# Four-column-group products for the first ffn layer, moved behind the products with the values, in an attention and ffn kernel

## The chip, the cores and the metric

One core of a Trainium2 chip runs the whole kernel. The metric is the device time of the kernel in microseconds; the median of three runs is compared, and one more execution was taken with the hardware profiler.

## The reference

A post-norm transformer layer over 4 batches of 1024 tokens with 128 features, in fp32. The attention has 16 heads of 8 features, with a second score term from a cross product of small projections; the ffn has 512 inner features.

```
q, k, v = split(x @ Wq.T + bq), split(x @ Wk.T + bk), split(x @ Wv.T + bv)      # 16 heads of 8
q_stp = q @ Wqs.T + bqs;  cross_kv = cross(k @ Wks.T + bks, v @ Wvs.T + bvs)   # 3 wide
scores = (einsum('bhqd,bhkd->bhqk', q, k) + einsum('bhqc,bhkc->bhqk', q_stp, cross_kv)) * temp
x = layernorm(x + (softmax(scores) @ v, heads joined) @ Wo.T + bo)
x = layernorm(x + relu(x @ W1 + b1) @ W2 + b2)
```

## The kernel before

The attention of one batch is cut into 8 units: two halves of the 512 queries by four groups of four heads. A unit has 8 chunks of 128 keys, and each chunk is worked on in two steps, so a unit has 16 steps (0 to 15) and a batch 128. An even step takes the scores of heads 0 and 2 of the group, an odd step those of heads 1 and 3 (`scores`, line 416: keys on the partitions, 512 queries in the columns). Each step also takes one tile of row maxima for a unit that comes later (`max_pass`, line 433): two products into a bank of 1024 columns, which VectorE reduces (line 805). The row products use the other half of the array's rows, so a score and a row product stand in pairs in time. In an odd step TensorE then makes the product with the values of the chunk before (`values`, line 449): four products of 32 output columns, one for each head, beside one another in `pv_bank`, fp32, so each goes through the array twice.

ScalarE reads each score bank with an exponential (line 679) that writes `probs`. At the end of a unit it copies `pv_bank` to `attn` (line 685), in the order of its program behind the exponentials of the odd step in which the last chunk's product with the values stands.

What is left of the layer, projections for the next batch and the tail of a half (normalising, output projection, layernorm, ffn), is given to steps as jobs by tables: `PROJECT`, and `tail_jobs` (line 108 on), whose keys are a unit and a step. Within a step every engine works through scores, row maxima, value product and then the jobs, in the order in which they stand in its own function. `tail_jobs(half)` runs twice a batch: the first half's tail lies in units 4 to 7 of its own batch, the second half's in units 0 to 3 of the next batch; the second half of the last batch is done by `closing_steps`, where nothing else is left. So there are seven tails in the main stages, and a closing one. Of the main stages' tails the last one lies where the row maxima run out, since there is no later unit: from step 8 of that unit on steps have no row products, and there the product with the values stands ahead of the last score of the step.

The first ffn product (job "ffn1", line 557) takes 128 of the 512 inner features at a time: weights `w1` 128x128, 512 tokens in the columns, fp32, four to a tail. ScalarE reads it with a Relu into `hid` (line 669). The second product (line 572) takes it up in the unit behind.

Scores, ffn products and the other staged jobs share three PSUM banks in turn, `score_bank0` to `2`. TensorE counts what it fills and ScalarE what it has read, and each product waits until the one three places before it has been read:

```
def score_slot(key):
    n = seg.number["score", key] - 1
    wait(pe, S["score_read"], seg.base["score"] + max(n - SCORE_RING + 1, 0))
    return score_bank[n % SCORE_RING]
```

The row products have two banks of their own under the same rule, counted by VectorE.

Of the kernel before, what the change touches and what calls it, by code (L numbers as in the profile page):

```python
# [15 lines left out]
P = 128  # L16
# [15 lines left out]
VW = 32  # L32
# [81 lines left out]
def tail_jobs(half):  # L114

    jobs = {(0, 0): [("resid", half)], (0, 13): [("divide", half)], (1, 0): [("oT", half)], (1, 4): [("wo_staged", half)],
            (1, 6): [("wo_stats", half)], (1, 7): [("stats1", half)], (2, 0): [("x1T", half)],
            (3, 7): [("stats2", half)], (3, 13): [("store_out", half)]}
    for t, at in enumerate((4, 6, 8, 12)):
        jobs[0, at] = [("norm_staged", (half, t))]  # L120
    for n, at in enumerate((2, 4, 6, 8)):
        jobs[2, at] = [("ffn1", (half, n))]
    for t, at in enumerate((0, 2, 4, 6)):
        jobs[3, at] = [("ffn2_staged", (half, t))]
    return jobs
# [135 lines left out]
def build(nc, x, x_t, w, out):  # L261
# [43 lines left out]
    with ExitStack() as ctx:  # L305
# [45 lines left out]
        x1T = sb("x1T", [P, HALF], F32)  # L351
# [25 lines left out]
        def W(name, a=0, n=None, rows=slice(0, P)):  # L377
            at, width = _W[name]
            return wt[rows, at + a:at + (width if n is None else a + n)]
# [17 lines left out]
        def _(pe):  # L397
            def emit(seg):
# [55 lines left out]
                def job(kind, i):  # L454
                    if kind == "weights":
                        pe.wait_ge(S["w_first"], 16)
                        bank = score_slot((kind, i))
                        for n, (a, s, b) in enumerate((("wk", "selAC", "bk"), ("wv", "selBD", "bv"))):
                            nc.tensor.matmul(bank[:, n * CR:(n + 1) * CR], W(a), W(s), start=True, stop=True)
                            mm = nc.tensor.matmul(bank[0:CR, 2 * CR + n:2 * CR + n + 1], W(s), col(b),  # L460
                                                  start=True, stop=True)
# [22 lines left out]
                    elif kind == "kbias":  # L484

                        bank = score_slot((kind, i))
                        for half in range(2):
                            mm = nc.tensor.matmul(bank[KB_AT * half:KB_AT * half + H, :], bqs_s[0:CR, :],
                                                  half_of(cross[0:CR], half), start=True, stop=True)
                        mm.then_inc(S["score_filled"], 1)  # L490
                    elif kind == "v":
                        if seg.opening and i == 0:
                            pe.wait_ge(S["w_rest"], 16)
                        bank = by_tile(score_slot((kind, i)))
                        for t in range(HT):
                            at = i * HALF + t * P
                            mm = nc.tensor.matmul(bank[:, t, :], xT[:, at:at + P], W("wvT"), start=True, stop=True)  # L497
                        mm.then_inc(S["score_filled"], 1)
                    elif kind == "max_rows":
                        wait(pe, S["max_split"], seg.after("max_split", ("max_split", i)))  # L500
                        for hh in range(GH):
                            mm = nc.tensor.matmul(pv_bank[VW * hh:VW * (hh + 1), 0:P], max_parts[:, hh, :], ident_b[:],  # L502
                                                  start=seg.opening, stop=True, skip_group_check=True)
                        mm.then_inc(S["max_turned"], 1)
                    elif kind == "norm":
                        half, t = i
                        wait(pe, S["attn_saved"], seg.after("saved", GROUPS - 1 if half == 0 else -1))
                        bank = by_tile(row_slot((kind, i))[:])
                        for g in range(GROUPS):
                            mm = nc.tensor.transpose(bank[:, g, :], attn[:, half, g, t * P:(t + 1) * P], W("ident"))  # L510
                        mm.then_inc(S["row_filled"], 1)
                    elif kind == "norm_staged":
                        half, t = i
                        wait(pe, S["attn_saved"], seg.after("saved", GROUPS - 1 if half == 0 else -1))
                        bank = by_tile(score_slot((kind, i)))
                        for g in range(GROUPS):
                            mm = nc.tensor.transpose(bank[:, g, :], attn[:, half, g, t * P:(t + 1) * P], W("ident"))  # L517
                        mm.then_inc(S["score_filled"], 1)
                    elif kind in ("warm", "warm_on"):
                        if kind == "warm_on":  # L520
                            wait(pe, S["max_copied"], seg.after("copied", ("max_rows", 0)))
                        for _ in range(i):
                            nc.tensor.matmul(pv_bank[:], zeros[:, 0:P], zeros[:], start=True, stop=True)
                    elif kind == "oT":
                        if seg.closing:
                            wait(pe, S["row_read"], seg.after("row", ("norm", (i, HT - 1))))
                        else:
                            wait(pe, S["o_divided"], seg.after("o_tok", ("divide", i)))
                        bank = score_slot((kind, i))
                        for t in range(HT):  # L530
                            mm = nc.tensor.transpose(bank[:, t * P:(t + 1) * P], o_tok[:, t, :], W("ident"))
                        mm.then_inc(S["score_filled"], 1)
                    elif kind == "wo":
                        wait(pe, S["score_read"], seg.after("score", ("oT", i)))
                        bank = by_tile(row_slot((kind, i))[:])
                        for t in range(HT):
                            mm = nc.tensor.matmul(bank[:, t, :], oT[:, t * P:(t + 1) * P], W("woT"),
                                                  start=True, stop=True)
                        mm.then_inc(S["row_filled"], 1)
                    elif kind == "wo_staged":  # L540
                        wait(pe, S["score_read"], seg.after("score", ("oT", i)))
                        bank = by_tile(score_slot((kind, i)))
                        for t in range(HT):
                            mm = nc.tensor.matmul(bank[:, t, :], oT[:, t * P:(t + 1) * P], W("woT"),  # L544
                                                  start=True, stop=True)
                        mm.then_inc(S["score_filled"], 1)
                    elif kind == "x1T":
                        wait(pe, S["ln1_done"], seg.after("ln1", ("stats1", i)))
                        bank = score_slot((kind, i))
                        for t in range(HT):  # L550
                            mm = nc.tensor.transpose(bank[:, t * P:(t + 1) * P], x1[:, t, :], W("ident"))
                        mm.then_inc(S["score_filled"], 1)
                    elif kind == "ffn1":
                        half, c = i
                        wait(pe, S["score_read"], seg.after("score", ("x1T", half)))
                        bank = score_slot((kind, i))
                        nc.tensor.matmul(bank[:], W("w1", c * P, P), x1T[:], start=True,  # L557
                                         stop=True).then_inc(S["score_filled"], 1)
                    elif kind == "ffn2":
                        half, t = i  # L560
                        wait(pe, S["score_read"], seg.after("score", ("ffn1", (half, FC - 1))))
                        bank = row_slot((kind, i))
                        for c in range(FC):
                            mm = nc.tensor.matmul(bank[:, 0:D], hid[:, c, t * P:(t + 1) * P], W("w2", c * P, P),
                                                  start=(c == 0), stop=(c == FC - 1))
                        mm.then_inc(S["row_filled"], 1)
                    elif kind == "ffn2_staged":
                        half, t = i
                        wait(pe, S["score_read"], seg.after("score", ("ffn1", (half, FC - 1))))
                        bank = score_slot((kind, i))  # L570
                        for c in range(FC):
                            mm = nc.tensor.matmul(bank[:, 0:D], hid[:, c, t * P:(t + 1) * P], W("w2", c * P, P),  # L572
                                                  start=(c == 0), stop=(c == FC - 1))
                        mm.then_inc(S["score_filled"], 1)
# [529 lines left out]
```

## Time and profile before

| | us |
|---|---|
| median of three runs | 832.77 |
| lowest and highest | 827.49, 832.92 |
| the profiled execution | 832.3 |
| its span, first to last instruction | 830.5 |
| TensorE busy | 765.7 (92%) |
| VectorE busy | 664.1 (80%) |
| ScalarE busy | 633.8 (76%) |
| GpSimd busy | 208.2 (25%) |

Shares are means over stages that have different limits, and a matmul counts as busy until its modelled end, which overlaps the start of the next one. In the order of time the distance from one start to the next is therefore the figure to use. In the rows PE is TensorE's matmul, PEld its weight load, DVE VectorE, ACT ScalarE. Idle time stands in brackets with what ended it.

### The profile page before, as it was taken

The page shows a single profiled execution, that of the slowest core. Times are in us where ns is not written, and L with a number is a line of the kernel's source. Part 1 is how long each engine was busy: PE and PEld are TensorE (multiplying, and loading weights), DVE is VectorE, ACT ScalarE, POOL GpSimd, SP SyncE. Part 2 cuts the span into 40 slices and gives each one's busy share as a digit, 9 for nine tenths or more (in the row PEclk, how much of TensorE's full clock was granted, in tenths as well). Part 3 has the DMA queues.
Part 4 walks back from the last instruction along what each step waited for, and adds up shares of the span by engine and source line. Part 5 has one row for each costly group of instructions (what it writes and reads, how often), then busy time and mean ns, then how long its engine had stood idle before and what let it go on. Part 6 is the DMA issues. An engine that isn't in the chain of part 4 may idle for free.

```text
span 830.5 us, 15897 instructions
## 1 busy us (share of the span) xinstructions
PE 765.7 (92%) x5053; PEld 232.3 (28%) x5053; DVE 664.1 (80%) x705; ACT 633.8 (76%) x1252; POOL 208.2 (25%) x333
## 2 busy tenths in 40 slices
PE   8389999999999999999989999999999999999876
PEld 4011222232232223332222223332232223222233
DVE  7577899789889888889878888888888988898012
ACT  4004988888888997888877997888888898888751
POOL 4100120324031421533031330624031302122021
PEclk9566999999999999999999999999999999999999
DMA  3760000045132000155132000135222000000000
GB/s 110 177 145 0 4 3 4 16 98 123 23 90 46 3 2 2 29 104 132 22 81 45 3 1 3 29 77 128 38 62 49 4 2 2 28 4 3 2 26 14
DMA packets 28687, 36.10 MB, mean 43 GB/s; under 512 B 7936, under 2 KB 16896, under 8 KB 28608
## 3 DMA queue, kind: packets, MB, share of 16 engines
q1 hardware_dynamic: 28608, 35.08, 18.6%
q8 instruction: 46, 0.75, 0.4%
q14 instruction: 33, 0.27, 0.1%
HBM read 18.94 MB, written 16.12 MB: 42 GB/s over the span
## 4 chain that ended last, share of the span: by engine, by line
PE 72%; DVE 10%; ACT 9%; issue 5%; DMA 2%; SPq 1%; POOL 0%; ACTq 0%; POOLq 0%; DVEq 0%
PE pv_bank L449 28%; PE score_bank L416 25%; ACT probs L679 8%; DVE neg_max L805 6%; PE score_bank L572 4%; PE score_bank L557 4%; PE row_bank L433 3%; PE score_bank L469 2%; PE score_bank L517 1%; DMA stacked_max<-max_row 1%; PE score_bank L544 1%; PE score_bank L481 1%; PE score_bank L497 1%; PE row_bank L473 1%; PE score_bank L482 1%
## 5 line engine op out<-in xcount | busy, mean ns | idle before, releaser
L805 DVE TENSOR_REDUCE neg_max<-row_bank 128x1 f32<-128x1024 f32 x512 | 614.1, 1220 | 107.5 <-PE row_bank L433 99.3
L679 ACT ACTIVATE probs<-score_bank 128x512 f32<-128x512 f32 x1024 | 544.8, 601 | 101.7 <-PE score_bank L416 98.4
L433 PE MATMUL row_bank<-k_op,q_op 51*128 51x512 bf16 x1024 | 331.8, 396 | 23.2 <-DMA k_op<-stacked_kb 13.1
L416 PE MATMUL score_bank<-q_op,k_op 54*128 54x512 bf16 x1024 | 319.9, 385 | 25.9 <-ACT probs L679 16.5
L449 PE MATMUL pv_bank<-probs,v_cur 128*32 128x512 f32 x2048 | 275.9, 611 | 0.7 <-ACT probs L679 0.7
L416 PEld LDWEIGHTS score_bank<-q_op,k_op 54*128 54x128 bf16 x1024 | 71.5, 94 | 346.8 <-ACT probs L679 301.4
L433 PEld LDWEIGHTS row_bank<-k_op,q_op 51*128 51x128 bf16 x1024 | 70.3, 94 | 68.9 <-DVE neg_max L805 50.3
L879 POOL CAST max_parts<-neg_max 128x16 bf16<-128x16 f32 x32 | 6.3, 196 | 252.5 <-DVE neg_max L805 252.5
L449 PEld LDWEIGHTS pv_bank<-probs,v_cur 128*32 128x32 f32 x2048 | 40.5, 108 | 77.5 <-issue 56.7
L915 POOL TENSOR_TENSOR pre_ln<-y_raw,x_b 128x128 f32<-128x128 f32 x28 | 12.9, 460 | 136.5 <-ACT y_raw L660 136.5
L644 ACT ACTIVATE max_row<-pv_bank 128x128 bf16<-128x128 f32 x32 | 8.9, 277 | 43.2 <-PE pv_bank L502 42.1
L557 PE MATMUL score_bank<-x1T,wt 128*128 128x512 f32 x64 | 35.2, 640 | 0.0
L716 DVE BATCH_NORM_STATS2 stats<-pre_ln 128x6 f32<-128x128 f32 x64 | 16.6, 282 | 22.8 <-POOL pre_ln L915 22.7
L572 PE MATMUL score_bank<-wt,hid 128*128 128x128 f32 x224 | 32.3, 287 | 2.2 <-ACT probs L679 2.2
L572 PEld LDWEIGHTS score_bank<-wt,hid 128*128 128x128 f32 x224 | 27.1, 191 | 14.1 <-issue 8.5
L669 ACT ACTIVATE hid<-score_bank,wt 128x512 f32<-128x512 f32 x32 | 22.0, 687 | 5.2 <-PE score_bank L557 4.0
L893 POOL TENSOR_TENSOR v_cur<-v_next,wt 128x256 f32<-128x256 f32 x16 | 12.3, 778 | 50.6 <-ACT v_next L648 31.4
L685 ACT ACTIVATE attn<-pv_bank 128x512 f32<-128x512 f32 x32 | 19.1, 597 | 4.3 <-PE pv_bank L449 3.0
L850 POOL TENSOR_SCALAR x<-pre_ln,mean_var,rstd 128x128 f32<-128x128 f32 x28 | 21.9, 795 | 1.2 <-POOL rstd L844 1.2
L850 POOL TENSOR_SCALAR y<-pre_ln,mean_var,rstd 128x128 f32<-128x128 f32 x28 | 21.9, 795 | 1.2 <-POOL rstd L844 1.2
L921 POOL TENSOR_TENSOR resid_bo<-resid_in,wt 128x512 f32<-128x512 f32 x8 | 10.2, 1270 | 45.3 <-DMA resid_in<-x 39.8
L908 POOL TENSOR_TENSOR pre_ln<-wo_raw,resid_bo 128x512 f32<-128x512 f32 x7 | 8.9, 1271 | 42.0 <-ACT wo_raw L657 42.0
(110 smaller groups left out, 426.0 us busy)
## 6 DMA issues: line engine op xcount, KB each, us to landing
q_op<-stacked_q SPq DMA_DIRECT2D x32, 192.0 KB
k_op<-stacked_k SPq DMA_DIRECT2D x32, 192.0 KB
stacked_q<-q_parts SPq DMA_DIRECT2D x16, 192.0 KB, 3.1
stacked_k<-k_parts SPq DMA_DIRECT2D x16, 192.0 KB, 3.0
xT<-x_t SPq DMA_DIRECT2D x4, 512.0 KB, 3.9
stacked_q<-q_parts SPq DMA_DIRECT2D x16, 128.0 KB, 3.1
stacked_k<-k_parts SPq DMA_DIRECT2D x16, 128.0 KB, 3.1
resid_in<-x SPq DMA_DIRECT2D x8, 256.0 KB, 3.0
```

Source lines behind the costliest of these rows:

```text
L416: nc.tensor.matmul(bank[:], k_op[rows, 2 * g + pair, c * P:(c + 1) * P], q_op[rows, 2 * g + pair, qh * HALF:(qh + 1) * HALF], start=True, ...
L433: mm = nc.tensor.matmul(half_of(bank, kh), q_op[r:r + KB, 2 * g + pair, q0:q0 + P], half_of(k_op[r:r + KB, 2 * g + pair], kh), start=True, ...
L449: mm = nc.tensor.matmul(pv_bank[VW * hh:VW * (hh + 1), :], v_cur[:, c, GH * g + hh, :], probs[:, c % PROBS_RING, hh, :], start=(c == 0), s ...
L469: nc.tensor.matmul(bank[0:rows, :], lhs, half_of(xT, i), start=True, stop=True).then_inc(S["score_filled"], 1)
L557: nc.tensor.matmul(bank[:], W("w1", c * P, P), x1T[:], start=True, stop=True).then_inc(S["score_filled"], 1)
L572: mm = nc.tensor.matmul(bank[:, 0:D], hid[:, c, t * P:(t + 1) * P], W("w2", c * P, P), start=(c == 0), stop=(c == FC - 1))
L669: nc.scalar.activation(hid[:, i[1], :], bank[:], ACT.Relu, bias=col("b1", i[1])).then_inc(S["score_read"], 1)
L679: nc.scalar.activation(probs[:, c % PROBS_RING, hh, :], bank[:], ACT.Exp).then_inc(S["score_read"], 1)
L685: nc.scalar.activation(attn[:, qh, g, :], pv_bank[:], ACT.Identity).then_inc(S["attn_saved"], 1)
L716: last = nc.vector.bn_stats(stats[:, t, :], pre_ln[:, t, :])
L805: nc.vector.tensor_reduce(neg_max[:, unit % 2, hh, t:t + 1], bank[:], AX_X, ALU.max, negate=True).then_inc(S["row_read"], 1)
L850: last = nc.gpsimd.tensor_scalar(to[:, t, :], pre_ln[:, t, :], mean_var[:, t, 0:1], rstd[:, t:t + 1], ALU.subtract, ALU.mult)
```

## The change

The four jobs "ffn1" of a tail move from the even steps 2, 4, 6 and 8 of their unit to the odd steps 3, 5, 7 and 9, where they stand behind the product with the values. Each product of 128 inner features becomes four of 32, which go to the four column groups of the array like the products with the values; the bank and what ScalarE reads stay the same. The closing stage's four products take the same form, in their old place.

```diff
-    for n, at in enumerate((2, 4, 6, 8)):
+    for n, at in enumerate((3, 5, 7, 9)):
         jobs[2, at] = [("ffn1", (half, n))]
...
                         bank = score_slot((kind, i))
-                        nc.tensor.matmul(bank[:], W("w1", c * P, P), x1T[:], start=True,
-                                         stop=True).then_inc(S["score_filled"], 1)
+                        for j in range(P // VW):
+                            mm = nc.tensor.matmul(bank[VW * j:VW * (j + 1), :], W("w1", c * P + VW * j, VW), x1T[:],
+                                                  start=True, stop=True)
+                        mm.then_inc(S["score_filled"], 1)
```

TensorE's program before, in unit 6 of batch 0, from one product with the values to the next, with the product of step 4 in between (L416 scores, L433 row maxima, L557 first ffn product, L449 values; a number behind a bank's name says which of the banks it is):

```order
L449 MATMUL pv_bank<-probs,v_cur 32x512 x4
L416 MATMUL score_bank0<-q_op,k_op 128x512
L433 MATMUL row_bank0<-k_op,q_op 128x512
L416 MATMUL score_bank1<-q_op,k_op 128x512
L433 MATMUL row_bank0<-k_op,q_op 128x512
L557 MATMUL score_bank2<-x1T,wt 128x512
L416 MATMUL score_bank0<-q_op,k_op 128x512
L433 MATMUL row_bank1<-k_op,q_op 128x512
L416 MATMUL score_bank1<-q_op,k_op 128x512
L433 MATMUL row_bank1<-k_op,q_op 128x512
L449 MATMUL pv_bank<-probs,v_cur 32x512 x4
```

The same stretch now (the ffn product is on line 558):

```order
L449 MATMUL pv_bank<-probs,v_cur 32x512 x4
L558 MATMUL score_bank2<-x1T,wt 32x512 x4
L416 MATMUL score_bank0<-q_op,k_op 128x512
L433 MATMUL row_bank0<-k_op,q_op 128x512
L416 MATMUL score_bank1<-q_op,k_op 128x512
L433 MATMUL row_bank0<-k_op,q_op 128x512
L416 MATMUL score_bank2<-q_op,k_op 128x512
L433 MATMUL row_bank1<-k_op,q_op 128x512
L416 MATMUL score_bank0<-q_op,k_op 128x512
L433 MATMUL row_bank1<-k_op,q_op 128x512
L449 MATMUL pv_bank<-probs,v_cur 32x512 x4
```

The ffn product stood between the second and the third score; it now stands behind the product with the values, and the four scores follow one another. The fourth of them has the bank of the first, and the third that of the ffn product.

ScalarE's program before, same unit, the exponentials of steps 4 and 5 with the Relu of step 4 among them, and the first of step 6:

```order
L679 ACTIVATE probs<-score_bank0 128x512
L679 ACTIVATE probs<-score_bank1 128x512
L669 ACTIVATE hid<-score_bank2,wt 128x512
L679 ACTIVATE probs<-score_bank0 128x512
L679 ACTIVATE probs<-score_bank1 128x512
L679 ACTIVATE probs<-score_bank2 128x512
```

And now, from the exponentials of step 2 to those of step 5 (the lines are two higher):

```order
L681 ACTIVATE probs<-score_bank1 128x512
L681 ACTIVATE probs<-score_bank2 128x512
L681 ACTIVATE probs<-score_bank0 128x512
L681 ACTIVATE probs<-score_bank1 128x512
L671 ACTIVATE hid<-score_bank2,wt 128x512
L681 ACTIVATE probs<-score_bank0 128x512
L681 ACTIVATE probs<-score_bank1 128x512
L681 ACTIVATE probs<-score_bank2 128x512
L681 ACTIVATE probs<-score_bank0 128x512
```

The Relu has moved from between the exponentials of one chunk to behind all four, ahead of the next chunk's first.

## Rows read from the trace of the kernel before

**Rows 1.** The page, part 1: busy time of each engine, share of span.

```profile
PE 765.7 (92%) x5053; PEld 232.3 (28%) x5053; DVE 664.1 (80%) x705; ACT 633.8 (76%) x1252; POOL 208.2 (25%) x333
```

**Rows 2.** The page, part 4: the chain that ended last, by engine.

```profile
PE 72%; DVE 10%; ACT 9%; issue 5%; DMA 2%; SPq 1%; POOL 0%; ACTq 0%; POOLq 0%; DVEq 0%
```

**Rows 3.** The page, part 5: VectorE's and ScalarE's groups; busy, mean ns, idle before, releaser.

```profile
L805 DVE TENSOR_REDUCE neg_max<-row_bank 128x1 f32<-128x1024 f32 x512 | 614.1, 1220 | 107.5 <-PE row_bank L433 99.3
L679 ACT ACTIVATE probs<-score_bank 128x512 f32<-128x512 f32 x1024 | 544.8, 601 | 101.7 <-PE score_bank L416 98.4
...
L669 ACT ACTIVATE hid<-score_bank,wt 128x512 f32<-128x512 f32 x32 | 22.0, 687 | 5.2 <-PE score_bank L557 4.0
```

**Rows 4.** Order of time, pairs with F: start, us, engine, line, operation, idle before.

```profile
300.13 1.07 PE L449 MATMUL pv_bank<-probs,v_cur 128*32 128x512 f32 x8
...
301.13 0.39 PE L416 MATMUL score_bank<-q_op,k_op 54*128 54x512 bf16 x1
...
301.36 0.38 PE L416 MATMUL score_bank<-q_op,k_op 54*128 54x512 bf16 x1
...
301.67 1.12 PE L557 MATMUL score_bank<-x1T,wt 128*128 128x512 f32 x2
...
302.72 0.39 PE L416 MATMUL score_bank<-q_op,k_op 54*128 54x512 bf16 x1
...
302.83 0.69 ACT L669 ACTIVATE hid<-score_bank,wt 128x512 f32<-128x512 f32 x1 [0.19 <-PE score_bank L557]
...
303.26 1.06 PE L449 MATMUL pv_bank<-probs,v_cur 128*32 128x512 f32 x8
...
303.41 1.07 ACT L679 ACTIVATE probs<-score_bank 128x512 f32<-128x512 f32 x2
```

**Rows 5.** Order of time, the pair without F behind them, and its end.

```profile
307.38 0.39 PE L416 MATMUL score_bank<-q_op,k_op 54*128 54x512 bf16 x1
...
307.81 2.06 ACT L679 ACTIVATE probs<-score_bank 128x512 f32<-128x512 f32 x4 [0.19 <-PE score_bank L416]
...
308.46 0.39 PE L416 MATMUL score_bank<-q_op,k_op 54*128 54x512 bf16 x1 [0.25 <-ACT probs L679]
...
308.78 1.06 PE L449 MATMUL pv_bank<-probs,v_cur 128*32 128x512 f32 x8
...
309.66 0.24 PE L502 MATMUL pv_bank<-ident_b,max_parts 128*32 128x128 bf16 x4
```

**Rows 6.** Order of time, a pair that follows a unit's end, batch 0.

```profile
113.14 1.06 PE L449 MATMUL pv_bank<-probs,v_cur 128*32 128x512 f32 x8
...
114.13 0.39 PE L416 MATMUL score_bank<-q_op,k_op 54*128 54x512 bf16 x1
...
114.27 0.60 ACT L685 ACTIVATE attn<-pv_bank 128x512 f32<-128x512 f32 x1
...
114.76 2.06 ACT L679 ACTIVATE probs<-score_bank 128x512 f32<-128x512 f32 x4
...
115.41 0.39 PE L416 MATMUL score_bank<-q_op,k_op 54*128 54x512 bf16 x1 [0.26 <-ACT probs L679]
...
115.73 1.07 PE L449 MATMUL pv_bank<-probs,v_cur 128*32 128x512 f32 x8
```

**Rows 7.** Order of time, the closing stage: the four products of line 557.

```profile
815.51 3.69 PE L557 MATMUL score_bank<-x1T,wt 128*128 128x512 f32 x8
```

**Rows 8.** Line 557 alone: idle ahead of it (us, times), by releaser.

```profile
  ACT probs L679: 11.9, 28
```

**Rows 9.** Order of time, TensorE: the product with the values ahead of that tail's first F.

```profile
293.88 1.06 PE L449 MATMUL pv_bank<-probs,v_cur 128*32 128x512 f32 x8
```

**Rows 10.** Order of time, TensorE: the last tail's first and last product with the values.

```profile
756.50 1.07 PE L449 MATMUL pv_bank<-probs,v_cur 128*32 128x512 f32 x8
...
771.17 1.07 PE L449 MATMUL pv_bank<-probs,v_cur 128*32 128x512 f32 x8
```

## The prediction

> **What bounds the kernel now.** I read the engines' shares first, then the chain that ended last, then the groups, then the order of time in three short stretches. The shares name TensorE, busy 92% of the span [rows 1], and the chain is 72% TensorE with 9% ScalarE and 10% VectorE in it [rows 2]. But the groups warn against reading this as "TensorE alone": 512 reductions of 1.22 us and 1024 exponentials of 0.60 us keep the two readers of PSUM nearly as full [rows 3]. What ends last has to be read from the stage.
>
> I call one pair of steps (two heads' scores, then the other two, each with its row-maximum products beside it) a pair, and the scores of its four heads e0, e2, e1, e3 in program order; pv is the product with the values, F one product of the first ffn layer, hid the ScalarE instruction that reads it.
>
> In a pair with F before the change TensorE never waits [rows 4]: pv at 300.13, e0 at 301.13 (1.00 behind pv), e2 at 301.36 (0.23 later), F at 301.67 (0.31 later), e1 at 302.72 (1.05 later), pv at 303.26 (0.54 later). The period is 3.13 us, the sum of TensorE's work. ScalarE has slack there: hid begins at 302.83 and the next exponential at 303.41, 0.58 later, while TensorE works through e1, e3 and pv.
>
> In a pair without F the limit is another one [rows 5]. e0 starts at 307.38, its exponential at 307.81, and e3 only at 308.46, with an idle of 0.25 put down to the exponentials. That is the ring of three score banks: with four scores behind one another e3 is the fourth and takes the bank of e0, so it waits until the exponential of e0 has read it, which is 0.65 behind the exponential's start (307.81 to 308.46). From e3 to pv are 0.32. The period here is a loop over two engines: e0, its exponential, e3, pv, next e0. It is 0.43 + 0.65 + 0.32 + 1.00 = 2.40 us. Two reductions of 1.22 [rows 3] are just as long, so VectorE gives no room either.
>
> **What the change does in this loop.** Behind the change every pair with F has the order e0, e2, e1, e3, pv, F. F comes out of the middle of the four scores, so they follow one another as in the pair without F, and the ring makes e3 wait for the exponential of e0 again. That would be harmless if ScalarE were free when e0 is done. It isn't: ScalarE now finds hid in its queue directly ahead of the exponential of e0, and hid can only start when F ends, which is when e0 starts.
>
> The trace of before has this case once in every unit: the copy of the finished attention bank (line 685) stands on ScalarE between a pv and the next e0 [rows 6]. e0 starts at 114.13, the copy at 114.27 (0.14 later), the exponential of e0 at 114.76, which is 0.63 behind e0 instead of 0.43, e3 at 115.41 (again 0.65 later), pv at 115.73. That pair lasts 115.73 − 113.14 = 2.59 us. For hid the same steps are longer by 0.09, since 0.58 pass from its start to the next exponential [rows 4] and 0.49 from the copy's [rows 6].
>
> **Costs, step by step, for one pair with F.**
> - F in four products of 32 columns: 8 matmul instructions and 8 weight loads where there were 2 and 2. The trace has the same form in pv (128*32 weights, 512 columns, fp32, 8 instructions). Followed by scores it takes 1.00 [rows 4]; followed by other 32-column products it takes 0.88 (308.78 to 309.66, the turned maxima of line 502) [rows 5]. So I take pv at 0.88 and F at 1.00, until e0. Bounds: not less than 0.86 each, as the closing stage's back-to-back products show (3.69 for four [rows 7], less the 1.12 that one takes with its end [rows 4], over three: 0.86); not more than 1.00 for pv and 1.06 for F, if the two don't run on into each other: +0.18.
> - e0 to hid 0.13, between the 0.11 of 302.72 to 302.83 [rows 4] and the 0.14 of the copy [rows 6], which are also the bounds (−0.02 to +0.01), and nearer to the copy because it follows 32-column products, as hid will. Hid to the exponential of e0 0.58, that to e3 0.65: e3 at 1.36 behind e0. Then pv at 1.68, F at 2.56, the next e0 at 3.56.
> - e1 takes the bank of F, which hid frees at 0.13 + 0.69 + 0.05 = 0.87 (0.69 its duration [rows 3]; 0.05 what 0.65 leaves behind an exponential of 0.60). That is before 1.36, so this wait is inside the one for e3. Queued behind it on TensorE are only e3 and its row product, which wait longer anyway. VectorE gets its two tiles in 3.56 and needs 2.44; it is no limit.
>
> So a period of 3.56 stands against 3.13: the change takes out of TensorE's work what F saves by standing behind pv (period by TensorE alone 3 × 0.23 + 0.32 + 0.88 + 1.00 = 2.89), and puts 0.67 of waiting in.
>
> **The sum.** 28 of the 32 products stand in the main stages [rows 8], four to a tail, seven tails. One tail, from the pv of step 1 to that of step 11, lasts 308.78 − 293.88 = 14.90 before [rows 5, 9]: four periods of 3.13 and one of 2.40. Afterwards: from pv 1 to pv 3 there is no F any more, and the attention copy that the early F hid now shows: 2.59 [rows 6]. Then four periods of 3.56, the last of them in place of the 2.40, since the hid of the fourth F now delays the fifth pair. 2.59 + 4 × 3.56 = 16.83, that is +1.93. Six tails are like that: +11.6.
>
> The seventh lies where the last row maxima run out; it lasts 771.17 − 756.50 = 14.67 before [rows 10]. There pv goes ahead of e3 from step 9 on, so the fourth F comes behind e3. Two periods of 3.56 behind the first 2.59; then F to e0 1.88 behind pv, e1 0.87 later, pv 0.31 later: 3.06; then pv to e3 1.00, to F 0.31, to e0 1.00, to e1 0.87, to pv 0.31: 3.49. Sum 16.26, +1.6.
>
> The closing four stand behind one another, each 0.86 from the next [rows 7], and two passes over 512 columns stay two passes: 0 (−0.4 to +0.2). The job issues nothing on VectorE, GpSimd or a DMA queue; what these do for later units comes 2 us later with TensorE and is waited for as before: 0.
>
> 11.6 + 1.6 = 13.2. The profiled execution took 832.3 (its span 830.5); 832.3 + 13.2 = 845.5. The median of the three runs shown, 832.77, is half a microsecond above it. I forecast **845.5 us**, slower by 1.6%.
>
> **Rivals.**
> - A, TensorE alone sets the pace (not slower). If e3 and e1 find their banks free, the period is the 2.89 above: 2.59 + 4 × 2.89 = 14.15 against 14.90, −0.75 a tail, 7 × −0.75 = −5.2: 827.1. For it: pairs with F are bound by TensorE now, with no idle [rows 4]. Against it: every pair with four scores behind one another shows the wait for e0's bank [rows 5, 6], and the ring stays at three. It decides from the point where the exponential of e0 starts under 0.04 behind e0 (e3 at 0.69, less 0.65); the rows show 0.43 at best. Chance 0.05.
>  The Trainium skill's rule for this is in TensorEngine Tiling (Array Packing), Key Properties: changing the tiling mode drains the engine, so fewer changes are better. The rows agree in that F starts 0.31 behind a score where a score starts 0.23 behind one, and that pv gives way to 32-column products after 0.88 and to scores after 1.00; by it alone the kernel comes out at 827. The same page, PSUM Bottleneck, warns that tiling makes TensorE faster but not the engine that empties PSUM, which may then be the limit. As a matter of throughput it would not be here: four exponentials follow one another at 0.49 (2.06 less 0.60, over three [rows 5]) and hid takes 0.58, together 2.54, under 2.89. The wait in rows 5 and 6 is one of order.
> - B, hid costs nothing. If hid were done so early that the exponential of e0 starts 0.43 behind e0 as in the pair without F: 2.40 + 0.88 = 3.28 a period, 2.59 + 4 × 3.28 = 15.71, +0.81 a tail, 7 × 0.81 = 5.7: 838.0. For it: ScalarE is idle when F ends. Against it: hid waits for the end of F even now (idle of 0.19 ahead of it [rows 4]), and the copy in the same place does delay the exponential [rows 6]. Chance 0.10.
> - C, pv and F don't run on into each other, or four products from one operand load slower than pv's four: 0.18 more on 28, +5.0: 850.5. For it: F's weights are of another tile. Against it: line 502's too, and it follows after 0.88 [rows 5]. Chance 0.10.
> - My forecast: 0.75, its own range 843 to 849 (−0.02 to +0.01 on 28 pairs is −0.6 to +0.3, the closing −0.4 to +0.2, the seventh tail's order ±0.5, and two runs of the three shown differ by 0.2, the third by 5).
>
> **How the numbers follow.** A measurement of this kernel can tell about 1% from no change, 8.3 us. A and B lie inside that (−0.6%, +0.7%), my forecast and C outside. 838 to 851 leaves out A and the edges of the others, under 2 in 10. Faster by over 1%: 0.03, the part of A that the scatter of the runs would put there; within 1%: the rest of A, B, and 0.05 of mine at its low edge, together 0.17; slower: the rest of mine and C, 0.80.
>
> **What would show it.** Right: pv to pv 3.56 in pairs behind an F; line 558 0.88 behind pv; hid directly ahead of the exponential of e0, which starts 0.7 behind e0; ScalarE's idle ahead of hid grown from 0.2 to most of a microsecond; e3 idle for the exponentials. TensorE's busy time falls while the span grows. Wrong: e3 0.23 behind e1 (A), the exponential of e0 0.43 behind e0 (B), line 558 1.00 behind pv (C), or a granted clock below 1.00 in these pairs, for which I have no term.

## The result and the profile after

| | before | changed |
|---|---|---|
| first comparison, median of 4 runs each | 832.65 | 842.38 |
| second comparison, median of 9 and of 5 runs | 829.8 | 841.5 |
| profiled execution, span | 830.5 | 839.0 |

The change makes the kernel slower. The first comparison gives a ratio of 1.0135 (95% interval 1.0087 to 1.0182), the second, with more runs on one chip, 1.0158 (1.0136 to 1.0181). The ratios here and below are over all runs of a comparison and are not the quotients of the medians beside them. The forecast was 845.5 us, 1.6% slower, in 838 to 851.

The page of the changed kernel, with the parts that answer to [rows 1 to 3]: busy time of the engines, the chain by engine, and the groups of the exponentials and of hid (busy, mean ns | idle ahead of it, releaser).

```profile
PE 763.9 (91%) x5243; PEld 232.8 (28%) x5245; DVE 662.0 (79%) x705; ACT 630.9 (75%) x1252; POOL 208.8 (25%) x333
...
PE 70%; ACT 12%; DVE 10%; issue 6%; DMA 1%; SPq 0%; POOL 0%; ACTq 0%; POOLq 0%; DVEq 0%
...
L681 ACT ACTIVATE probs<-score_bank 128x512 f32<-128x512 f32 x1024 | 541.6, 601 | 90.2 <-PE score_bank L416 87.0
...
L671 ACT ACTIVATE hid<-score_bank,wt 128x512 f32<-128x512 f32 x32 | 22.0, 687 | 26.6 <-PE score_bank L558 26.6
```

TensorE is busy 763.9 us where it was 765.7, in a span that is 8.5 us longer. The ffn products alone have gone from 35.2 to 32.8 us; the total shows no clear fall, since the second executions, which come further down, have 762.6 us before and 764.2 with the change. In the chain ScalarE's share has risen from 9% to 12%. And the group of hid tells where it waits: the instruction takes 687 ns as before, but the idle time ahead of it has gone from 5.2 to 26.6 us over its 32 executions, all of it put down to the product of line 558.

The order of time in a pair behind an F, which answers to [rows 4] (start, us, engine, line; idle in brackets):

```profile
297.39 1.06 PE L449 MATMUL pv_bank<-probs,v_cur 128*32 128x512 f32 x8
...
298.27 1.04 PE L558 MATMUL score_bank<-x1T,wt 128*32 128x512 f32 x8
...
299.25 0.39 PE L416 MATMUL score_bank<-q_op,k_op 54*128 54x512 bf16 x1
...
299.38 0.69 ACT L671 ACTIVATE hid<-score_bank,wt 128x512 f32<-128x512 f32 x1 [0.91 <-PE score_bank L558]
299.47 0.38 PE L416 MATMUL score_bank<-q_op,k_op 54*128 54x512 bf16 x1
...
299.97 2.05 ACT L681 ACTIVATE probs<-score_bank 128x512 f32<-128x512 f32 x4
...
300.12 0.39 PE L416 MATMUL score_bank<-q_op,k_op 54*128 54x512 bf16 x1 [0.27 <-ACT hid L671]
...
300.61 0.39 PE L416 MATMUL score_bank<-q_op,k_op 54*128 54x512 bf16 x1
...
300.93 1.06 PE L449 MATMUL pv_bank<-probs,v_cur 128*32 128x512 f32 x8
```

Read it from pv to pv. F starts 0.88 behind pv, and e0 0.98 behind F (297.39, 298.27, 299.25). Hid starts 0.13 behind e0, where ScalarE has waited for it 0.91; only 0.59 after its start comes the first exponential, 0.72 behind e0. e1 waits for the bank that hid frees (0.27 idle, 0.87 behind e0), e3 comes 1.36 behind e0 and 0.64 behind the start of the exponentials, pv 0.32 later. The period is 300.93 − 297.39 = 3.54 us, and behind an F the trace has it 26 times to the hundredth, four times in each of six tails and twice in the seventh.

A tail, from the pv of step 1 to that of step 11 in TensorE's order of time, answers to [rows 5, 9]:

```profile
291.25 1.07 PE L449 MATMUL pv_bank<-probs,v_cur 128*32 128x512 f32 x8
...
308.01 1.06 PE L449 MATMUL pv_bank<-probs,v_cur 128*32 128x512 f32 x8
```

16.76 us, as in all of the first six; the gaps are 2.59 and four of 3.54. And the last one, which answers to [rows 10]:

```profile
763.30 1.06 PE L449 MATMUL pv_bank<-probs,v_cur 128*32 128x512 f32 x8
...
779.53 1.06 PE L449 MATMUL pv_bank<-probs,v_cur 128*32 128x512 f32 x8
```

16.23 us: 2.59, two of 3.54, 3.05 and 3.51. Against the profile of before (14.96 in the first tail and the last but one, 14.90 in the four between them, 14.67 in the last) that is 2 × 1.80 + 4 × 1.86 + 1.56 = 12.6 us.

The two spans differ by 8.5 only, since other stretches differ too. The largest is the opening. In one stretch of the profile of before, 66 to 90 us (length, busy time and count of each engine, then the granted share of TensorE's clock, which is third from the end):

```profile
66.00:90.00 24.00, 22.35 (x120) 4.41 (x120) 18.64 (x16) 13.05 (x27) 0.83 (x4) 0.72 0.01 3
```

and of the changed kernel:

```profile
66.00:90.00 24.00, 22.14 (x148) 5.35 (x148) 22.68 (x21) 17.49 (x35) 0.84 (x4) 1.00 0.01 3
```

In the changed kernel's execution the clock was granted in full in this stretch, in that of before at 0.72 on the mean, so part of it at the lower of the two levels; the fourth product with the values came at 76.5 us instead of 80.9. That is 4.4 us which the tails don't know of. Two smaller differences, of 1.2 us more at the loop's jump and of 1.0 us less at two unit starts, come back in the last section. 12.6 − 4.4 + 1.2 − 1.0 = 8.4.

### The profile page after: what moved, and what is told of

The parts are those of the page before. It is cut to its first block, busy times and chain, and to the rows that moved or that the text cites. A ratio compares the mean times of both kernels' runs of the same rounds, so it can differ in the third digit from the quotient of the medians.

```text
span 839.0 us, 16279 instructions
## 1 busy us (share of the span) xinstructions
PE 763.9 (91%) x5243; PEld 232.8 (28%) x5245; DVE 662.0 (79%) x705; ACT 630.9 (75%) x1252; POOL 208.8 (25%) x333
## 4 chain that ended last, share of the span: by engine, by line
PE 70%; ACT 12%; DVE 10%; issue 6%; DMA 1%; SPq 0%; POOL 0%; ACTq 0%; POOLq 0%; DVEq 0%
PE pv_bank L449 28%; PE score_bank L416 24%; ACT probs L681 9%; DVE neg_max L807 6%; PE score_bank L574 4%; PE score_bank L558 3%; PE row_bank L433 3%; ACT hid L671 2%; PE score_bank L469 1%; PE score_bank L517 1%; PE score_bank L544 1%; PE score_bank L481 1%; PE score_bank L497 1%; PE row_bank L473 1%; PE score_bank L482 1%
## 5 line engine op out<-in xcount | busy, mean ns | idle before, releaser
L416 PE MATMUL score_bank<-q_op,k_op 54*128 54x512 bf16 x1024 | 322.7, 382 | 35.4 <-ACT probs L681 18.4
L433 PE MATMUL row_bank<-k_op,q_op 51*128 51x512 bf16 x1024 | 332.8, 392 | 23.0 <-DMA k_op<-stacked_kb 13.2
L449 PE MATMUL pv_bank<-probs,v_cur 128*32 128x512 f32 x2048 | 274.8, 606 | 0.7 <-ACT probs L681 0.7
L416 PEld LDWEIGHTS score_bank<-q_op,k_op 54*128 54x128 bf16 x1024 | 72.6, 93 | 353.5 <-ACT probs L681 289.0
L433 PEld LDWEIGHTS row_bank<-k_op,q_op 51*128 51x128 bf16 x1024 | 71.2, 94 | 67.7 <-DVE neg_max L807 49.1
L449 PEld LDWEIGHTS pv_bank<-probs,v_cur 128*32 128x32 f32 x2048 | 40.5, 108 | 73.4 <-issue 53.1
L671 ACT ACTIVATE hid<-score_bank,wt 128x512 f32<-128x512 f32 x32 | 22.0, 687 | 26.6 <-PE score_bank L558 26.6
L558 PE MATMUL score_bank<-x1T,wt 128*32 128x512 f32 x256 | 32.8, 593 | 0.0
```

Of the source, the lines that this page charges most:

```text
L416: nc.tensor.matmul(bank[:], k_op[rows, 2 * g + pair, c * P:(c + 1) * P], q_op[rows, 2 * g + pair, qh * HALF:(qh + 1) * HALF], start=True, ...
L433: mm = nc.tensor.matmul(half_of(bank, kh), q_op[r:r + KB, 2 * g + pair, q0:q0 + P], half_of(k_op[r:r + KB, 2 * g + pair], kh), start=True, ...
L449: mm = nc.tensor.matmul(pv_bank[VW * hh:VW * (hh + 1), :], v_cur[:, c, GH * g + hh, :], probs[:, c % PROBS_RING, hh, :], start=(c == 0), s ...
L558: mm = nc.tensor.matmul(bank[VW * j:VW * (j + 1), :], W("w1", c * P + VW * j, VW), x1T[:], start=True, stop=True)
L671: nc.scalar.activation(hid[:, i[1], :], bank[:], ACT.Relu, bias=col("b1", i[1])).then_inc(S["score_read"], 1)
```

## The experiments

The theory on record: the new place lets hid stand on ScalarE directly ahead of the exponential of e0, and the ring of three score banks hands that delay to e3. The rivals: the 32-column products themselves are slow; TensorE's order alone matters (four scores behind one another, or the changes of tiling mode, that is, between products that split the array by columns and products that split it by rows), whatever ScalarE does.

**The place alone.** Against the changed kernel:

```diff
-                        for j in range(P // VW):
-                            mm = nc.tensor.matmul(bank[VW * j:VW * (j + 1), :], W("w1", c * P + VW * j, VW), x1T[:],
-                                                  start=True, stop=True)
-                        mm.then_inc(S["score_filled"], 1)
+                        nc.tensor.matmul(bank[:], W("w1", c * P, P), x1T[:], start=True,
+                                         stop=True).then_inc(S["score_filled"], 1)
```

> The new place (steps 3, 5, 7, 9) with the old form (one product of 128 columns). My theory (the place makes the wait, hid ahead of the next pair's first exponential): the wait stays, and on top pv and F no longer run on into each other, so pv to pv behind an F is 1.00 + 1.05 + 1.36 + 0.32 = 3.73 us against 3.54 in the changed kernel; about 16 us above the kernel before. Rival (the four 32-column products are what is slow, the place is harmless): the gap falls to at most 3.13 and the kernel comes out level with the one before.

Measured: 846.25 us against 831.1, ratio 1.0211 (1.0178 to 1.0243). A pair behind an F, in order of time:

```profile
298.51 1.07 PE L449 MATMUL pv_bank<-probs,v_cur 128*32 128x512 f32 x8
...
299.51 1.13 PE L557 MATMUL score_bank<-x1T,wt 128*128 128x512 f32 x2
...
300.57 0.39 PE L416 MATMUL score_bank<-q_op,k_op 54*128 54x512 bf16 x1
...
300.67 0.69 ACT L669 ACTIVATE hid<-score_bank,wt 128x512 f32<-128x512 f32 x1 [1.07 <-PE score_bank L557]
...
301.26 2.05 ACT L679 ACTIVATE probs<-score_bank 128x512 f32<-128x512 f32 x4
...
301.90 0.39 PE L416 MATMUL score_bank<-q_op,k_op 54*128 54x512 bf16 x1
...
302.22 1.07 PE L449 MATMUL pv_bank<-probs,v_cur 128*32 128x512 f32 x8
```

The gap from pv to pv is 3.71 (3.73 expected). F follows pv after 1.00 instead of 0.88, and e0 follows F after 1.06; from there on the steps are those of the changed kernel (hid 0.10 behind e0, the exponentials 0.59 behind hid, e3 0.64 later, pv 0.32 later). The place makes the loss, and the new form takes 0.17 a pair of it back.

**The form alone.** Against the changed kernel:

```diff
-    for n, at in enumerate((3, 5, 7, 9)):
+    for n, at in enumerate((2, 4, 6, 8)):
```

> The new form (four products of 32 columns) in the old place (steps 2, 4, 6, 8). My theory: TensorE alone still sets the pace there, F to the next score 1.00 instead of 1.05, so pv to pv 3.08 instead of 3.13, about 1.4 us off the kernel before, too little to be told in the median. Rival (the form is slow): pv to pv 3.5 here too, about 11 us above the kernel before.

Measured: 827.33 us against 831.1 (12 runs of it), ratio 0.9967 (0.995 to 0.9984). In order of time:

```profile
293.20 1.06 PE L449 MATMUL pv_bank<-probs,v_cur 128*32 128x512 f32 x8
...
294.73 1.07 PE L558 MATMUL score_bank<-x1T,wt 128*32 128x512 f32 x8
...
295.73 0.39 PE L416 MATMUL score_bank<-q_op,k_op 54*128 54x512 bf16 x1
...
295.87 0.69 ACT L671 ACTIVATE hid<-score_bank,wt 128x512 f32<-128x512 f32 x1 [0.16 <-PE score_bank L558]
...
296.26 1.06 PE L449 MATMUL pv_bank<-probs,v_cur 128*32 128x512 f32 x8
...
296.45 1.08 ACT L681 ACTIVATE probs<-score_bank 128x512 f32<-128x512 f32 x2
```

The gap is 3.06 to 3.07 (293.20 to 296.26), F to the next score 1.00, and the exponential behind hid starts 0.58 after it while TensorE is in e3 and pv, so nobody waits for it. The form isn't slow. The tails are 0.22 shorter than before, 1.5 us in all; the gain by the ratio is 2.7 us, and its interval of 1.3 to 4.2 us holds the 1.5. This version is faster than both kernels, than the one before by 0.3%.

**F ahead of pv.** In the odd steps TensorE makes F first, then the product with the values; ScalarE's order stays. Against the changed kernel:

```diff
+first = [j for j in step.jobs if j[0] == "ffn1" and step.pv and step.maxima]
+for kind, i in first:
+    job(kind, i)
 if step.pv and (step.maxima or not step.exp):
     values(*step.pv)
 for kind, i in step.jobs:
-    job(kind, i)
+    if (kind, i) not in first:
+        job(kind, i)
```

> The changed kernel with F ahead of pv in TensorE's step instead of behind it (the fourth F of the very last tail stays where it was). My theory: hid runs beside pv, so the next pair's first exponential is on time (0.43 to 0.48 behind its score) and e1 finds its bank; but F is now the fifth score-bank product in a row and waits for the exponential of e2, to 1.57 to 1.62 behind e0. Gap 1.57 + 0.88 + 1.00 = 3.45 to 3.50, against 3.54; a tail 16.4 us against 16.75. Rival (only the order of tiling modes on TensorE counts): the modes are as in the changed kernel, so 3.54 stays and e0's exponential stays 0.71 behind e0.

Measured: 840.33 us against 831.1, ratio 1.0123 (1.0098 to 1.0148). In order of time, a pair in batch 1:

```profile
301.36 0.39 PE L416 MATMUL score_bank<-q_op,k_op 54*128 54x512 bf16 x1
...
301.78 2.07 ACT L685 ACTIVATE probs<-score_bank 128x512 f32<-128x512 f32 x4 [0.46 <-PE score_bank L416]
...
302.43 0.39 PE L416 MATMUL score_bank<-q_op,k_op 54*128 54x512 bf16 x1 [0.25 <-ACT probs L685]
...
302.92 1.06 PE L558 MATMUL score_bank<-x1T,wt 128*32 128x512 f32 x8
...
303.80 1.04 PE L449 MATMUL pv_bank<-probs,v_cur 128*32 128x512 f32 x8
...
304.05 0.69 ACT L675 ACTIVATE hid<-score_bank,wt 128x512 f32<-128x512 f32 x1 [0.21 <-PE score_bank L558]
...
304.77 0.39 PE L416 MATMUL score_bank<-q_op,k_op 54*128 54x512 bf16 x1
```

Now hid is read beside pv (304.05, pv from 303.80 on), the exponential of e0 is on time (0.42 behind it), and e3 comes 1.07 behind e0. In its place F waits: 0.49 behind e3 where it could follow after 0.32, which is 1.56 behind e0, and the exponentials that start at 301.78 have released the second bank by then, at 301.78 + 0.49 + 0.65 = 302.92. The gap is 3.42 in the middle batches and 3.57 in the first and last, where 3.45 to 3.50 was expected, and the tails are 16.27 and 16.88; why the first and last batches lie 0.07 above the range was not settled. With the same tiling modes in another order the wait has moved to another bank of the same ring, so it isn't the modes that decide.

**Half of hid.** Against the changed kernel:

```diff
-nc.scalar.activation(hid[:, i[1], :], bank[:], ACT.Relu, ...
+nc.scalar.activation(hid[:, i[1], 0:HALF // 2], bank[:, 0:HALF // 2], ACT.Relu, ...
...
-hid[:, c, t * P:(t + 1) * P]
+hid[:, c, (t % 2) * P:(t % 2 + 1) * P]
```

> The changed kernel with hid reading half of its columns (256 of 512; the second product uses that half twice, so half of the first layer's result is left out). TensorE's order and work are the same. My theory: hid's duration stands in the loop, one for one; 256 columns with a bias take 0.47 instead of 0.69 by the line that writes the keys, so the exponential of e0 starts 0.50 behind e0 instead of 0.71 and the gap is 3.33 instead of 3.54. Rival (the wait comes from TensorE's order alone, four scores behind one another): 3.54 stays.

Measured: 835.84 us against 829.79, ratio 1.0084 (1.0058 to 1.0109). In order of time:

```profile
298.25 1.04 PE L558 MATMUL score_bank<-x1T,wt 128*32 128x512 f32 x8
...
299.22 0.39 PE L416 MATMUL score_bank<-q_op,k_op 54*128 54x512 bf16 x1
...
299.36 0.47 ACT L671 ACTIVATE hid<-score_bank,wt 128x256 f32<-128x256 f32 x1 [0.90 <-PE score_bank L558]
...
299.73 2.05 ACT L681 ACTIVATE probs<-score_bank 128x512 f32<-128x512 f32 x4
...
300.37 0.39 PE L416 MATMUL score_bank<-q_op,k_op 54*128 54x512 bf16 x1
...
300.69 1.06 PE L449 MATMUL pv_bank<-probs,v_cur 128*32 128x512 f32 x8
```

The kernel leaves out half of the first layer's result. TensorE's program is the same, hid takes 0.47 instead of 0.69, the exponentials start 0.51 behind e0 and the gap is 3.33 where it was 3.54: 0.21 shorter for a hid that is 0.22 shorter. So hid's duration stands in the loop, and within a hundredth one for one.

**Hid on VectorE.** F goes into the row maxima's banks, and VectorE makes hid. Against the changed kernel (the waits for hid count the row banks then):

```diff
-    "ffn1": {"score": 1},
+    "ffn1": {"row": 1},
...
-bank = score_slot((kind, i))
+bank = row_slot((kind, i))
...
+nc.vector.tensor_scalar(hid[:, i[1], :], bank[:, 0:HALF], col("b1", i[1]), 0.0,
+                        ALU.add, ALU.max).then_inc(S["row_read"], 1)
```

> The changed kernel with F in the row maxima's banks and hid made by VectorE (add and maximum in one instruction), so that ScalarE has the exponentials alone and the three score banks the scores alone. My theory: what is left is the loop of the pair without F, lengthened by F: e0's exponential 0.43 to 0.48 behind e0, e3 0.65 later, 0.32, 0.88, 1.00: gap 3.28 to 3.33. VectorE has 2.44 + 0.69 = 3.13 in it and is just below. The wait for e0's bank stays, so it doesn't come back to 3.13; about 6 us above the kernel before. Rival (hid's place on ScalarE costs nothing): 3.54 stays or grows, since VectorE gets more. Rival A of the prediction (free banks give 2.89) would need e3 0.23 behind e1.

Measured: 836.94 us against 829.79, ratio 1.0095 (1.0065 to 1.0126). In order of time:

```profile
301.20 0.39 PE L416 MATMUL score_bank<-q_op,k_op 54*128 54x512 bf16 x1
...
301.34 0.75 DVE L760 TENSOR_SCALAR hid<-row_bank,wt 128x512 f32<-128x512 f32 x1 [0.32 <-PE row_bank L558]
...
301.63 2.06 ACT L677 ACTIVATE probs<-score_bank 128x512 f32<-128x512 f32 x4 [1.27 <-PE score_bank L416]
...
301.65 0.38 PE L416 MATMUL score_bank<-q_op,k_op 54*128 54x512 bf16 x1
...
302.15 0.39 PE L433 MATMUL row_bank<-k_op,q_op 51*128 51x512 bf16 x1
...
302.28 0.39 PE L416 MATMUL score_bank<-q_op,k_op 54*128 54x512 bf16 x1
...
302.68 1.06 PE L449 MATMUL pv_bank<-probs,v_cur 128*32 128x512 f32 x8
```

The exponential of e0 is on time (0.43 behind e0) and e3 comes 1.08 behind e0, as in [rows 5]. The gap is 3.33, the upper end of the 3.28 to 3.33 expected, in all four batches. The rows show why: the row product beside e1 waits until VectorE has read F's bank (301.34 + 0.75 = 302.09, start at 302.15), so the last row product comes later too, and pv, which stands behind it, comes 0.40 behind e3 instead of 0.32. This is near what rival B of the prediction would have been. It is still 0.20 above the 3.13 of before, since e3 waits for e0's bank in any case.

This run also parts two waits that go together in the changed kernel. There e1 waits for F's bank, which hid frees, and e3 follows e1 by 0.49; the profile's chain runs through this wait (F, hid, e1, e3), because e3, with e1's row product just ahead of it, shows no idle time of its own. Here e1 starts at 301.65, 0.22 behind e2 and with no wait, and e3 still comes only 0.63 behind e1. What stays the same in the rows of all these profiles is the distance from the exponential of e0 to e3, 0.64 to 0.65. So e3 waits for that exponential, as the theory has it, and not for e1.

**Both kernels once more.**

> The kernel before once more, unchanged, for its opening. If the 4.4 us that the profiled execution of the changed kernel gained in the first 81 us belong to the execution (how long the granted clock stays at half there), the opening up to the fourth product with the values moves by some us between executions of this same program too. If they belong to the change, it comes at 80.9 us again, as in the profile of before.

It took 828.98 us. Its row for 66 to 90 us:

```profile
66.00:90.00 24.00, 22.11 (x138) 5.02 (x138) 21.91 (x19) 16.36 (x33) 0.84 (x4) 0.93 0.01 3
```

The fourth product with the values comes at 77.1 us instead of 80.9, in the same program.

> The changed kernel once more, unchanged, timed against the kernel before in five rounds on one chip. The seven tails of the two profiles differ by 1.86 twice, 1.85 four times... in sum 12.6 us (two of 14.96 and four of 14.90 grown to 16.76, one of 14.67 grown to 16.23). If these are the whole effect and the 9.7 us between the first medians were smaller by the scatter of a few executions (the length of the opening at half the granted clock), more runs of both give 12 to 13 us, ratio 1.015. If the change also gives something back elsewhere, the medians stay near 9.7 us, ratio 1.012, while the tails of this profile stay at 16.76.

(Where this counts the tails out, two grew by 1.80, four by 1.86 and the last by 1.56.) Measured: 841.5 us against 829.8, ratio 1.0158 (1.0136 to 1.0181), which is 11.3 to 15.0 us. The tails of the profile are 16.76 six times, and the row for 66 to 90 us is

```profile
66.00:90.00 24.00, 21.90 (x144) 5.35 (x148) 22.69 (x21) 17.50 (x35) 0.84 (x4) 1.00 0.01 3
```

The opening at the lower clock belongs to the execution and not to the change: the kernel with F ahead of pv, which has the changed form too, had its fourth product with the values at 81.9 us, and the row

```profile
66.00:90.00 24.00, 21.12 (x118) 4.24 (x116) 19.21 (x17) 13.97 (x28) 0.84 (x4) 0.77 0.01 3
```

So the tails' 12.6 us fit the 11.3 to 15.0 us of the second comparison. The 9.7 us between the first medians come from four executions each, of which those of the kernel before differ by up to 5.4 us; that scatter is enough for the difference of 3 us, though most of these executions have no trace that would show where it lies.

## Why the prediction was right, and where single steps missed

- What ends last in a pair with F and without it: shown. The form alone, in the old place, stays TensorE's sum, at 3.07; every variant with four scores in a row waits for a bank of the ring. The sign named for it, idle time of e3, did not come: the idle time stands ahead of e1 (0.27, put down to hid), and e3's wait shows in the distances alone.
- Hid directly ahead of the exponential of e0: shown from both sides. A shorter hid shortens the gap by as much; a hid on another engine or beside pv lets the exponential start on time. That TensorE's busy time falls was forecast too, and holds for the ffn products (35.2 to 32.8 us) but not clearly for the total.
- The price of a pair: 3.56 worked out, 3.54 measured. The 0.02 are F to e0, 0.98 where I took 1.00 from pv. The attention copy was a good stand-in for hid: 2.59 came in the first gap of each tail, and hid started 0.13 behind e0.
- pv and F run on into each other: 0.88, as line 502 had it. C is out.
- The sum: 13.2 worked out, 12.6 in the tails of the traces. Six tails of 16.76 instead of 16.83 are 0.4, and two tails were 14.96 before and not 14.90, which is 0.1. The seventh tail's order with pv ahead of e3 came out at 16.23 for 16.26.
- The closing four: 3.64 us in place of [rows 7]'s 3.69, so the 0 holds.
- Two terms that were wrong and nearly cancel, which is luck: transfers were to be waited for as before, at 0, and two unit starts became 1.0 us shorter; for the jump of the loop there was no term, and it became 1.2 us longer.
- A term that was missing: I had none for the clock in the opening, which moved one execution by 4 us and can move the median of a few with it. The forecast of 845.5 stands on one profiled execution, whose opening was slow. It lies 3 us above the first median; the 0.6 us of the terms explain little of that, and the opening is the likely rest, which is argued and not shown.
- Rule and measurement: The Trainium skill, TensorEngine Tiling (Array Packing), Key Properties, says that a change of tiling mode drains the engine. The runs agree in direction: with F behind pv the 32-column form saves 0.17 a pair (3.71 to 3.54), in the old place 0.05 to 0.06 (3.13 to 3.07). That it is the draining that costs, no run here shows. What the form saves is real, but the place costs 3.71 − 3.13 = 0.58 a pair, and 0.17 of that comes back.

Rival A would have needed e3 0.23 behind e1; it came 0.49 behind it in the changed kernel, and no variant reached 2.89. Whether another arrangement of the three banks could was not tried.

## What to carry to other kernels

Before moving a product to where TensorE changes its mode least, look at what its reader stands in front of on its own engine. Here a product behind pv has its reader start when the next pair's scores do, ahead of their exponentials. With the ring of three banks the fourth score pays for it: 0.22 us of the reader's duration made 0.21 us of the pair. An instruction that the old trace shows in the same position (here the copy of line 685, once in a unit) can give the price before the change is made.

## What the runs showed of the hardware

- The granted clock of the opening differs between executions of one program: 0.72 and 0.93 of full in the same 24 us stretch of the kernel before, 4 us of its time.
- The four-column form, in all six profiles that have it, took longer at the jump back of the loop over batches: the second gap there (from the first pv of the new pass to the next) was 4.66 to 5.29 us, against 3.46, 3.48 and 3.70 in the two profiles of the kernel before and the one of the place alone. The trace shows where the time lies: in the six, the fourth of that first pv's four products starts 1.25 to 2.02 us behind the first, in the other three 0.02. Each F has 12 more instructions in this form, 16279 in the whole profile of the changed kernel instead of 15897; whether that is the cause was not tried.
- In the same six profiles a wait that the other three show is missing: there the first score of a unit waits for the transfer of the row maxima into `q_op`, here in the second execution of the kernel before:

```profile
573.43 0.38 PE L416 MATMUL score_bank<-q_op,k_op 54*128 54x512 bf16 x1 [1.15 <-DMA q_op<-stacked_max]
```

It lengthened one gap to 3.67, 4.10 and 3.97 in those three, where the others have 2.88. At the same place one batch earlier, ahead of the jump, the gaps are 3.12, 2.93 and 3.09 in the three and 2.88 in the six, so the longer jump doesn't explain it. The differences at the jump and at these two unit starts nearly cancel; why the transfer is in time with the new form was not settled.
